# The first batch tile gathered as two half tiles, its first chunk fed through DRAM

**Trace summary.** How to read it: one execution, slowest core, us unless ns; L and a number is a source line. 1 busy time by engine, 2 the same in 40 slices (tenths; PEclk the granted TensorE clock), 3 DMA queues, 4 the chain that set the end, 5 groups by cost and what they waited for, 6 DMA issues and landing times.

```text
span 458.1 us, 6652 instructions
## 1 busy us (share of the span) xinstructions
PE 438.0 (96%) x2375; PEld 378.5 (83%) x2375; DVE 384.2 (84%) x441; ACT 234.3 (51%) x345; POOL 247.1 (54%) x213
## 2 busy tenths in 40 slices
PE   1998989889999999999999999999999999999998
PEld 1996777678888878888888888888888878888987
DVE  5458889999887999998988999898877999787781
ACT  1156565556453664467445564655445555545341
POOL 5777878878777788777717884587600000000000
PEclk9999999999999999999999999999999999999999
DMA  8991543354656665655655566666655455544400
GB/s 302 375 329 26 165 131 105 93 149 103 155 152 177 176 167 155 159 165 156 172 161 169 160 170 168 171 157 166 175 154 161 145 160 174 166 143 135 117 1 2
DMA packets 46924, 71.77 MB, mean 157 GB/s; under 512 B 9287, under 2 KB 17835, under 8 KB 46890
## 3 DMA queue, kind: packets, MB, share of 16 engines
q1 hardware_dynamic: 40234, 69.51, 48.3%
q0 software_dynamic: 6656, 1.82, 5.6%
HBM read 66.34 MB, written 4.96 MB: 156 GB/s over the span
## 4 chain that ended last, share of the span: by engine, by line
PE 77%; DVE 11%; ACT 5%; issue 4%; DMA 3%; SPq 1%; DVEq 0%; ACTq 0%
PE psA L481 8%; PE psB L482 8%; PE psA L471 7%; PE psA L472 7%; PE psB L476 7%; PE psB L473 7%; PE psO L512 7%; PE psO L509 7%; PE psO L511 6%; DVE Qb L891 4%; ACT QHb L663 3%; PE psA L414 2%; PE psB L414 2%; DMA w2raw<-in_w2c 2%; PE psX L405 1%
## 5 line engine op out<-in xcount | busy, mean ns | idle before, releaser
L392 POOL DMA_INDIRECT E<-in_table,idx x208 | 246.8, 1187 | 82.5 <-issue 62.4
L663 ACT CAST QHb<-Qb 127x1024 fp32r<-127x1024 f32 (+1 forms) x95 | 99.8, 1051 | 132.3 <-DVE Qb L891 130.9
L901 DVE TENSOR_TENSOR QLb<-Qb,QHb 127x1024 fp32r<-127x1024 f32 (+1 forms) x95 | 116.2, 1231 | 18.9 <-ACT QHb L663 18.3
L891 DVE TENSOR_TENSOR Qb<-R,S 127x1024 f32<-127x1024 f32 (+1 forms) x93 | 113.7, 1222 | 17.0 <-PE psB L482 8.9
L471 PE MATMUL psA<-QHb,AH 127*128 127x512 f32 (+1 forms) x192 | 76.5, 398 | 4.5 <-ACT QHb L663 4.1
L481 PE MATMUL psA<-QLb,AH 127*128 127x512 f32 (+1 forms) x192 | 75.6, 394 | 1.3 <-DVE QLb L901 0.8
L472 PE MATMUL psA<-QHb,AL 127*128 127x512 f32 (+1 forms) x192 | 75.1, 391 | 0.0
L482 PE MATMUL psB<-QLb,BH 127*128 127x512 f32 (+1 forms) x192 | 75.1, 391 | 0.0
L476 PE MATMUL psB<-QHb,BL 127*128 127x512 f32 (+1 forms) x192 | 74.9, 390 | 0.0
L473 PE MATMUL psB<-QHb,BH 127*128 127x512 f32 (+1 forms) x192 | 74.9, 390 | 0.0
L669 ACT ACTIVATE A<-psO,shift,scale 128x256 f32<-128x256 f32 x56 | 31.5, 563 | 49.4 <-PE psO L512 49.3
(11 more groups left out here) (168 smaller groups left out, 675.4 us busy)
## 6 DMA issues: line engine op xcount, KB each, us to landing
R<-XD SPq DMA_DIRECT2D x93, 234.0 KB
S<-XD SPq DMA_DIRECT2D x62, 234.0 KB
TRS<-XD SPq DMA_DIRECT2D x78, 80.0 KB
XD<-X SPq DMA_DIRECT2D x62, 78.0 KB
TQ<-XD SPq DMA_DIRECT2D x26, 156.0 KB
E<-in_table,idx POOLq DMA_INDIRECT x208
w1raw<-in_w1c SPq DMA_DIRECT2D x3, 832.0 KB, 11.9
d1raw<-in_W SPq DMA_DIRECT2D x1, 2048.0 KB, 19.7
```

The lines of the kernel that those rows point to most:

```text
L392: pool.indirect_dma_start(E[p][:, ND + f, :], None, table, bass.IndirectOffsetOnAxis(ap=idx[:, t, f:f + 1], axis=0), element_offset=f * V ...
L663: copy(grouped(c, g, QHb, QHs)[p, :, :], grouped(c, g, Qb, Qs)[p, :, :]).then_inc(qh_done, 1)
L891: last = tt(Qb[g][p, :, :], R[p, g:g + 1, :].broadcast_to([p.stop, 2, CW]), S[c % 2][p, :, :], ALU.mult)
L901: last = tt(grouped(c, g, QLb, QLs)[p, :, :], grouped(c, g, Qb, Qs)[p, :, :], grouped(c, g, QHb, QHs)[p, :, :].bitcast(fp32), ALU.subtract)
```

**Timings so far.**

| what | value |
|---|---|
| median of 3 runs | 460.79 us (460.72 to 461.95) |
| profiled execution, its own time | 459.97 us |
| its span | 458.1 us |
| PE busy | 438.0 us, 96% of the span |
| DVE busy | 384.2 us, 84% |
| ACT busy | 234.3 us, 51% |
| 208 gathers on POOL | 246.8 us, 1187 ns each |
| mean granted clock | 0.999 of full speed |

**Reference program.**

```python
linear_logits = dense_x @ dense_W + dense_b + lin_emb[fld, discrete_x].sum(axis=1)
x_embeds = emb_W[fld, discrete_x]                       # 26 fields x 16
h = concatenate([x_embeds.reshape(B, -1), dense_x], axis=1)
h = relu(bn(h @ W1 + b1)); h = relu(bn(h @ W2 + b2)); h = relu(bn(h @ W3 + b3))
dnn_logits = h @ Wout + bout
x0 = concatenate([x_embeds, dense_x[:, :, None] * dense_proj], axis=1)   # 39 fields
xj, p_list = x0, []
for W in (cin_W0, cin_W1, cin_W2):
    cin_out = einsum('bcd,bnd,fcn->bfd', xj, x0, W)
    p_list.append(cin_out.sum(axis=-1)); xj = cin_out
cin_logits = concatenate(p_list, axis=1) @ cin_out_W + cin_out_b
return linear_logits + dnn_logits + cin_logits
```

**Patch.** Tile 0 is gathered as two halves of 64 rows. A gather still fetches 128 rows, 64 of one field and 64 of a second one, so 13 gathers complete a half. The first half holds the chunks 0 and 1, of 8 embedding columns by 64 rows each. Fields of the lower and upper 64 partitions are joined by a matmul with two stacked identities (`folded`) in place of the transposes, for the four x blocks and the dense input of tile 0. The x blocks of chunks 0 and 1 stand between the products of `w1raw`. Chunk 0 goes through DRAM as the others do; its A products stand ahead of its B products. The ten warm matmuls, the `EF` copies and the early rounding of two parts of W1 are gone; W1 is loaded after chunk 0's factors, W2 and W3 after chunk 1's, and the two parts of W1 are rounded in the first chunks.

```diff
-    late = {2: (0, 2), 3: (1, 0), 4: (3, 3), 5: (3, 6), 6: (4, 0), 8: (6, 1)}
+    late = {2: (0, 3), 3: (1, 0), 4: (3, 3), 5: (3, 6), 6: (4, 0), 8: (6, 1)}
...
-        early = {0: (1, 0), 1: (3, 4), 3: (9, 4)}
+        early = {0: (2, 0), 1: (3, 4), 3: (9, 4)}
+        if t == 0:
+            jobs[1, 0].append(("dh",))
...
-HIGHS = {(0, 4): [(1, 2)], (0, 6): [(1, 3)], (1, 3): [(2, 0)], (1, 6): [(2, 1)],
+HIGHS = {(0, 4): [(1, 0)], (0, 5): [(1, 1)], (0, 6): [(1, 2)], (1, 1): [(1, 3)], (1, 3): [(2, 0)], (1, 6): [(2, 1)],
          (2, 3): [(2, 2)], (2, 6): [(2, 3)], (3, 0): [(3, 0)]}
-LOWS = {(3, 0): [(1, 2), (1, 3), (2, 0), (2, 1)], (3, 4): [(2, 2), (2, 3), (3, 0)]}
-EARLYK = 2
+LOWS = {(2, 4): [(1, 0)], (3, 0): [(1, 1), (1, 2), (1, 3), (2, 0), (2, 1)], (3, 4): [(2, 2), (2, 3), (3, 0)]}
+FIRSTS = (0, 2) + tuple(range(NG, NC, NG))
...
+        consts_in = sb("consts_in", [P, 2 * P + HALF])
+        ident, folded = consts_in[:, 0:P], consts_in[:, SI:SI + HALF]
...
-            sp.dma_start(idx[:, :, :], discrete_x.rearrange("(p t) f -> p t f", t=NT)).then_inc(idx_in, 16)
+            halves = discrete_x.rearrange("(h p t) f -> p h t f", h=2, t=NT)
+            for j in range(2):
+                sp.dma_start(idx0[j * HALF:(j + 1) * HALF, :, :],
+                             halves[:, :, 0, j * FH:(j + 1) * FH]).then_inc(idx0_in, 16)
...
+            sp.dma_start(dns0[:, :, :], dense_x.rearrange("(h p t) f -> p h t f", h=2, t=NT)[:, 1, 0:1, :]).then_inc(dns_in, 16)
             sp.dma_start(w0a[:, :, :], w0[:, 0, :, :]).then_inc(w0_in, 16)
             sp.dma_start(w0b[:, :, :], w0[:, 1, :, :]).then_inc(w0_in, 16)
-            sp.dma_start(d1raw[:, :, :].rearrange("p k (h c) -> p (k h) c", c=CW),
-                         W1.rearrange("q p c -> p q c")).then_inc(d_in[0], 16)
-            sp.dma_start(d2raw[:, :, :], W2.rearrange("q p c -> p q c")).then_inc(d_in[1], 16)
-            sp.dma_start(d3raw[:, :, :].rearrange("p (q k) c -> p q (k c)", k=2),
-                         W3.rearrange("q p c -> p q c")).then_inc(d_in[2], 16)
+            sp.dma_start(idx[:, :, :], discrete_x.rearrange("(p t) f -> p t f", t=NT)).then_inc(idx_in, 16)
...
-            sp.wait_ge(set_done, 4)
-            for n in range(1, NC):
+            sp.wait_ge(set_done, SETS)
+            factors(0)
+            sp.dma_start(d1raw[:, :, :].rearrange("p k (h c) -> p (k h) c", c=CW),
+                         W1.rearrange("q p c -> p q c")).then_inc(d_in[0], 16)
+            factors(1)
+            sp.wait_ge(t_ps, 4)
+            sp.dma_start(d2raw[:, :, :], W2.rearrange("q p c -> p q c")).then_inc(d_in[1], 16)
+            sp.dma_start(d3raw[:, :, :].rearrange("p (q k) c -> p q (k c)", k=2),
+                         W3.rearrange("q p c -> p q c")).then_inc(d_in[2], 16)
+            for n in range(2, NC):
...
+            pool.wait_ge(idx0_done, 1)
+            for h in range(2):
+                for f in range(FH):
+                    pool.indirect_dma_start(E[0][:, h * NH + ND + f, :], None, table,
+                                            bass.IndirectOffsetOnAxis(ap=idx0[:, h, f:f + 1], axis=0),
+                                            element_offset=f * V * SW).then_inc(emb0_in[h], 16)
             pool.wait_ge(idx_in, 16)
-            for t in range(NT):
+            for t in range(1, NT):
...
-                if t == 0:
-                    nc.gpsimd.memset(spare[:, :], 0.0).then_inc(taken, 1)
...
+            def x_transpose(n):
+                g = n % NG
+                if n < NG:
+                    pe.wait_ge(ex_done, n + 1)
+                else:
+                    pe.wait_ge(ex_done, 2 * (n // NG) + min(g, 1) + 3)
+                if n:
+                    pe.wait_ge(xt_free, n)
+                if n < NG:
+                    for j in range(DG):
+                        first = (n % 2 * 2 * DG + 2 * j) * N
+                        last = mm(psX[0:XR, j * HALF:(j + 1) * HALF], EX[:, first:first + XR], folded, start=True, stop=True)
+                else:
+                    for d in range(0, DG, 2):
+                        first = (g * DG + d) * N
+                        last = nc.tensor.transpose(psX[0:XR, d // 2 * P:(d // 2 + 1) * P], EX[:, first:first + XR], ident)
+                last.then_inc(xt_full, 1)
+
+            def dnn_half(h):
+                pe.wait_ge(ed_done, h + 1)
+                for k in range(K0):
+                    last = mm(psD[:, k * P + h * HALF:k * P + (h + 1) * HALF], ED[:, k * P:(k + 1) * P], folded,
+                              start=True, stop=True)
+                return last
+
+            def dnn_first():
+                pe.wait_ge(bt_lo, 3)
+                dnn_half(0).then_inc(half_ps, 1)
+
+            def dnn_transpose(t):
+                if t == 0:
+                    dnn_half(1).then_inc(dn_full, 1)
+                    return
+                pe.wait_ge(ed_done, t + 2)
+                pe.wait_ge(in_l, 2 * t)
+                for k in range(K0):
+                    last = nc.tensor.transpose(psD[:, k * P:(k + 1) * P], ED[:, k * P:(k + 1) * P], ident)
+                last.then_inc(dn_full, 1)
...
-            for _ in range(WARM):
-                mm(psX[:, 0:PW], w1raw[:, 0, :], w1raw[:, 0:2, :], start=True, stop=True)
-            pe.wait_ge(id_in, 16)
...
+                if n == 14:
+                    pe.wait_ge(id_in, 16)
+                    x_transpose(0)
+                if n == 24:
+                    x_transpose(1)
...
-            pe.wait_ge(ef_dve, 1)
-            direct(S0, psA[1])
-            pe.wait_ge(ef_act, 1)
-            direct(R0, psB[1])
+            run = {"xt": x_transpose, "dh": dnn_first, "dn": dnn_transpose, "out": outputs, "bt": turned_tail}
+
+            def first_a(g, ks):
+                pe.wait_ge(qh_done, POS[g] + 1)
+                for k in ks:
+                    a, b, h, l = operands(0, k)
+                    mm(a[:, :], AH[0:KR, k, :], h, start=k == 0, stop=False)
+                    mm(a[:, :], AL[0:KR, k, :], h, start=False, stop=False)
+                pe.wait_ge(ql_done, POS[g] + 1)
+                for k in ks:
+                    a, b, h, l = operands(0, k)
+                    mm(a[:, :], AH[0:KR, k, :], l, start=False, stop=k == 5)
+
+            def first_b(ks):
+                for k in ks:
+                    a, b, h, l = operands(0, k)
+                    mm(b[:, :], BH[0:KR, k, :], h, start=k == 0, stop=False)
+                    mm(b[:, :], BH[0:KR, k, :], l, start=False, stop=False)
+                pe.wait_ge(bt_lo, 2)
+                for k in ks:
+                    a, b, h, l = operands(0, k)
+                    last = mm(b[:, :], BL[0:KR, k, :], h, start=False, stop=k == KT - 1)
+                    if k in (1, 3, 5, KT - 1):
+                        last.then_inc(grp_done, 1)
+                    for kind, *which in JOBS[0, k]:
+                        run[kind](*which)
+
+            pe.wait_ge(a_lo, 3)
+            pe.wait_ge(t2_act, 1)
+            first_a(0, (0, 1))
+            first_a("s", (KT - 1,))
             turned_pairs()
-            pe.wait_ge(ef_dve, 2)
-            direct(S1, psD)
-            x_transpose(1)
-            pe.wait_ge(a_lo, 3)
-            pe.wait_ge(bt_hi, 1)
-            pe.wait_ge(first_hi, 1)
-            high_products(0, 0, bt_lo)
-            pe.wait_ge(ef_dve, 3)
-            direct(S3, psO[0])
-            pe.wait_ge(first_lo, 1)
-            low_products(0, 0)
-            pe.wait_ge(bt_lo, 2)
-            pe.wait_ge(ef_act, 2)
-            direct(R1, psO[1])
-            pe.wait_ge(qh_done, 1)
-            high_products(0, 1)
-            pe.wait_ge(ef_act, 3)
-            pe.wait_ge(mul_done, 1)
-            direct(R2, psB[1])
-            pe.wait_ge(ql_done, 1)
-            low_products(0, 1)
-
-            run = {"xt": x_transpose, "dn": dnn_transpose, "out": outputs, "bt": turned_tail}
+            first_a(1, (2, 3))
+            pe.wait_ge(bt_hi, 2)
+            first_b((0, 1))
+            first_b((2, 3))
+            first_a(2, (4, 5))
+            first_b((4, 5))
+            first_b((KT - 1,))
...
-            first_weights(0)
-            first_weights(1)
...
+            def spread_half(h, g):
+                act.wait_ge(emb0_in[h], 16 * FH)
+                act.wait_ge(dense_done, 1)
+                ds, wide = slice(g * 2 * DG, (g + 1) * 2 * DG), EX[:, :].rearrange("b (d n) -> b d n", n=N)
+                copy(wide[0:HALF, ds, 0:NH], E[0][0:HALF, h * NH:(h + 1) * NH, ds].rearrange("b n d -> b d n"))
+                copy(wide[HALF:P, ds, NH:N],
+                     E[0][HALF:P, h * NH + ND:(h + 1) * NH, ds].rearrange("b n d -> b d n")).then_inc(ex_done, 1)
+
+            def spread_dnn_half(h):
+                lower, upper, first, end = slice(0, HALF), slice(HALF, P), h * NH + ND, (h + 1) * NH
+                if h:
+                    act.wait_ge(half_ps, 1)
```

(208 more changed lines are left out.)

212 lines of the change are left out of this document (62 added, 150 removed).

**Outcome.** New time over old: 1.0299, so slower.

The changed kernel takes 475.55 us (median of 6 runs, 472.65 to 477.66), the kernel before 460.81 us beside it; the ratio is 1.0299, 95% interval 1.0247 to 1.0352. The profiled execution, the fastest of the six, took 472.65 us with a span of 470.9 us, 12.8 us more than before. TensorE's busy time grew by only 3.5 us (441.5 against 438.0), so most of the loss is waiting.

A forecast was written before the change was run, and what follows sets the result against it. TensorE, nearly always busy from about 54 us, was taken as the bound, so only the start could gain: about 4.5 us, less 0.8 and 2.8, plus 1 to 2 absorbed, saving 2 to 2.5; 458.5 us, range 455.5 to 462.

The forecast's parts named there:

- The early gather: Start of the kernel: with half the gathers, a half tile is there before 25 us.
- Chunk 0's factors came through DRAM: Start: chunk 0's factors arrive while the w1raw products still run; its A products can start when those end, near 35.5 us.
- An x block of four products: TensorE: four products with 78 of 128 columns replace transposes in an x block, estimated at 1.0 to 1.1 us.
- chunk 1 near 49 us: TensorE's start: after 42 products (9.7 us), one x block (1.1) and 2 to 3 us more, chunk 1 starts about 4.5 us earlier.
- The sum: Whole kernel: net about 1 us from the start, plus 1 to 2 us of later waits absorbed; 2 to 2.5 us saved.
- the way to the other side: First chunks: weights queue ahead of factors of chunks 1 and 2, VectorE limits; 3 to 5 us lost, near 463; slower 0.20.
- the later rounding of W1 would mostly not be seen by TensorE: First chunks: two W1 parts rounded later cost DVE and ACT time that TensorE should mostly not see; no size given.
- the 3.6 us of later waits: TensorE's later waits: with DVE and ACT ahead, 1 to 2 us of the 3.6 are absorbed.
- the rival that made VectorE the limit of the first chunks: First chunks: VectorE, with postponed W1 work, becomes the limit, alongside queued weights; 3 to 5 us lost; slower 0.20.
- The dense input of tile 0: TensorE: eight products of 0.43 us in place of 0.60 for the dense input give back 2.8 us.

**Why the prediction was wrong.**

The forecast was 458.5 us, faster; the kernel took 475.55 us, 3.0% more than before.

**The main cause.** More than half of the loss comes from the DMA queue. The factors of the first chunks now go to DRAM and back (write of the turned field values, the x block, then loads of the factors) between 26 and 71 us, and between 34 and 65 us 4.5 MB of weights are loaded through the same queue of SyncE; a small write lands about when the large load issued ahead of it does. The write of chunk 1's x block (156 KB) took 10.11 us behind the 2 MB of W1, against 1.87 us for chunk 0's with nothing ahead; that of chunk 2 took 6.56 us behind W2 and W3. TensorE then waited 6.17 us before chunk 2. With the load of W1 alone put back ahead of chunk 0's factors the kernel took 467.92 us, which gives back about 8 of the 14.7 us; in the traces 6.5 of the 12.1 us lost at the first dense product. With all three loads put there it took 475.22 us, because then the write of chunk 0's block took 7.72 us. The kernel before had no such choice to make: its chunk 0 was transposed straight into PSUM, and its first write came at 41.55 us, when the weights were loaded, and took 1.94 us.

The Trainium skill, "DMA: Bandwidth & Descriptors", section "Queues, rings and completion order", says that the DMAs of one issuing sequencer share that sequencer's rings and that each DMA engine consumes descriptors in ring order. The trace agrees: a write issued 0.6 us after the load of W1 landed 10.11 us later, 0.5 us after that load; and with chunk 2's x block emptied sooner, its write was issued 6 us sooner and landed only 2 us sooner, behind W2 and W3.

**What held.** The early gather did its work: half of tile 0 was in place and spread when TensorE came to it, with a wait of 0.41 us at 24.56 us. Chunk 0's factors came through DRAM while the products of `w1raw` still ran, and the first pair product started when those ended, at 37.09 us. An x block of four products cost 1.09 us at the start, as estimated at 1.0 to 1.1; in the chunks it cost 0.52 to 0.58.

**The step that failed: chunk 1 near 49 us.** It started at 54.03 us. The sum let the products of `w1raw` end at 35.5 us, two x blocks among them, and added small waits of 2 to 3 us for `G`, the matrix that B is made of, and the weights. They ended at 37.1, because they began 1.3 us later (the first load that TensorE needs was issued 1.2 us later, behind longer index loads) and took in a wait of 0.41 us. VectorE, busy with chunk 0's own products, took up the last part of the matrix for `G` only at 39.91 us. So `G` was turned at 42.36 us, where the kernel before had it at 38.54, 5.3 to 5.4 us after the end of those products in both, and the B half of chunk 0 could not start before that. Chunk 0 ended at 52.5 us, about 1 us sooner than before and not 4.5, and then stood still for 1.55 us for chunk 1's factors. The queue is not the reason for this part: with W1 loaded early chunk 1 had no wait and started at 53.62 us, against 53.61 before. That the order on VectorE is the reason is read from its timeline; no run changed it.

**The step that cost most: the sum had nothing for the queue.** The prediction had the weights queueing ahead of the factors only as the way to the other side, at 463 us, with 3 to 5 us lost against its sum. The mechanism was right; the lost time was 17 us against the sum, and the chance given to a slower kernel, 0.20, was too small, though the transfers' sizes and their order in the diff were known. What was missing is that the delays follow one another: the late factors of chunk 1 held back the copy of chunk 2's block on ScalarE to 57.76 us (49.01 before), and its write then queued again. So chunk 2 started at 73.33 us against 63.85. After that wait TensorE's granted clock was 0.50 from 72 to 76 us and 0.70 from 76 to 80, but this did not delay the first dense product: from the start of chunk 2 to it the changed kernel took 27.64 us, and with W1 loaded early, at a clock of 1.00, 27.65.

**The third step that failed: the later rounding of W1 would mostly not be seen by TensorE.** The stretch from chunk 2 to the first dense product took 24.98 us before, and VectorE was busy for 26.54 of its 27.64 us in the changed kernel. With W1 loaded early, rounding its first two parts ahead of the chunks shortened it from 27.65 to 25.79 us. The time went from 467.92 to 466.88 us, with overlapping intervals, so an effect on the end is not shown. The sum had 1 to 2 of the 3.6 us of later waits absorbed; up to the first dense product they grew to 10.7 us instead, 8.1 of them for chunk factors. The part of the rival that made VectorE the limit of the first chunks thus holds for this stretch, with 2.7 us.

**What was sized wrong without deciding.** The dense input of tile 0 was put at 2.8 us more, eight products of 0.43 us against 0.60; its two halves took 0.87 us (58.75 to 59.62) and 1.13 us in the stretch with the slow clock, against 0.35 for the transposes of before (their busy time of 0.60 has an overlap in it). The products were priced from the narrow products at the start, and took half of that in the chunks.

**What stays open.** With W1 early, 6.8 us are still missing. In that trace chunk 2 starts 3.0 us late (a wait of 1.99 us and about 0.9 us of dearer products in chunk 1), the stretch that VectorE sets adds 2.7, and 0.9 comes later. What the wait before chunk 2 is worth by itself no run showed: emptying its x block sooner only put its write behind W2 and W3. A kernel with the loads behind chunk 2's factors, and the rounding of W2 moved with them, wasn't tried, nor one with the weights loaded by another engine.

**What to carry to other kernels.**

Before a stage is sent through DRAM earlier, list what the same queue carries in that stretch, in order of issue: here a write of 156 KB took 2.2 to 2.6 us with nothing issued shortly ahead of it (once 3.95), about 4 us right behind the loads of the chunk before, and 7 to 11 us behind 2 to 2.5 MB, about as long as the rest of the load in front. Moving the load does not help if it then stands before another small transfer that is on the path. Follow the delay through the whole loop, from write to load to product to rounding to the next write, since each turn starts late and can queue again. And before a clock or a wait is priced, ask which engine sets the pace of the stretch behind it: here VectorE did, and a TensorE at half pace cost nothing there.

**What the runs showed of the hardware that was not expected.**

The first nine products of chunk 0 ran at half pace under a granted clock shown as full. Window of the changed kernel, and TensorE's timeline in it:

```profile
36.00:38.00 2.00, 2.00 (x8) 1.80 (x8) 1.72 (x2) 1.46 (x2) 1.63 (x2) 1.00 0.71 229
```

```profile
38.08 0.63 PE L543 MATMUL psA<-QHb,AH 117*128 117x512 f32 x1
38.50 0.63 PE L544 MATMUL psA<-QHb,AL 117*128 117x512 f32 x1
...
43.70 0.39 PE L543 MATMUL psA<-QHb,AH 117*128 117x512 f32 x1
43.94 0.39 PE L544 MATMUL psA<-QHb,AL 117*128 117x512 f32 x1
```

They start 0.43 us apart, as in the stretch with a granted clock of 0.50, and from 43.5 us on 0.23 apart; the windows from 38 to 44 us read 1.00 as well. Ahead of them TensorE had run only narrow fp32 products of 40 and 64 columns; in the kernel before, five products of 256 columns (ten records) stood there. No run put such products back, so that they make the difference isn't shown. The Trainium skill, "TensorE: Matmul & The Clock Gate", section "Wait — 56ns, not 53.3ns?", puts 426.7 ns between products of 512 columns in the cold state and 215.7 ns in the warm one; the trace's 0.43 us agrees with it and its 0.23 us lies a little above, and the granted clock of the window does not tell the two apart here. Nine products at 0.2 us more are 1.8 us, but all nine stand ahead of the wait for `G` at 42.36 us, which at full pace would have been longer by as much.

The issue of a transfer can hold SyncE when much is queued. With W1 early, the issue after it took 8.90 us; in the changed kernel, without W1 ahead, the same issue took 0.63 us. In the kernel before, the issues of W2 and W3 right behind W1 took 9.15 and 6.06 us. From SyncE's queue with W1 early:

```profile
8.89 0.43 SPq L337 DMA_DIRECT2D d1raw<-in_W  x1
9.37 8.90 SPq L339 DMA_DIRECT2D idx<-in_discrete_x  x1
```
